# Attention loop of a two-layer gated cross-attention kernel: the quad of maxima moves behind the fourth score

### What is the reference?

```python
q = (query @ Wq.T + bq).reshape(B, S, H, D).transpose(0, 2, 1, 3)
k, v = ...                                              # the same from the context, 1444 keys
scores = einsum('bhqd,bhkd->bhqk', q, k) / sqrt(D)
scores = where(mask, scores, neg_inf)                   # layer 0 only
attention = softmax(scores, axis=-1)                    # layer 1: then times a gate per key
x = x + tanh(g) * (einsum('bhqk,bhkd->bhqd', attention, v) @ Wo.T + bo)
```

### Which lines change?

In both layers a tile's order becomes: two scores, value products, two scores, quad of maxima, `beside`. Before, layer 0 had the quad between the second score and the value products, and layer 1 between the third and the fourth score. `max_rows` (one tile of a batch) now comes after the fourth score. No other line changes.

```diff
                         scores(b, t, 0)
                         scores(b, t, 1)
-                        if quad and l == 0:
-                            max_quad(*quad)
                         if t >= 1:
                             weigh(b, t - 1)
                         elif b >= 1:
                             weigh(b - 1, KEY_TILES - 1)
                         scores(b, t, 2)
+                        scores(b, t, 3)
                         if t == ROW_SLOT and b < B - 1:
                             max_rows(b + 1)
-                        if quad and l == 1:
+                        if quad:
                             max_quad(*quad)
-                        scores(b, t, 3)
                         beside(b, t)
```

### What did one profiled run look like?

The page is one execution under the profiler, slowest core; times in us unless marked ns, Lnnn a source line. Parts: engine busy times, 40 slices in busy tenths (PEclk is TensorE's granted clock), DMA queues, the critical chain, the costliest instruction groups (busy, mean ns, idle before and its releaser), DMA issues.

```text
span 1069.7 us, 24592 instructions
## 1 busy us (share of the span) xinstructions
PE 912.3 (85%) x9812; PEld 631.5 (59%) x9812; DVE 749.6 (70%) x1420; ACT 579.7 (54%) x1214; POOL 309.6 (29%) x276
## 2 busy tenths in 40 slices
PE   4569899999999987699997679999999998842996
PEld 2126566666666654588885236566666656532885
DVE  6676677777676727589997966877877874042996
ACT  2305465665655575256664135777767767621664
POOL 2600202112112100167673501242234212002764
PEclk9558899999999998599998657999999998865999
DMA  6670404034032110376551620431342231016651
GB/s 152 113 160 2 101 13 113 30 85 112 30 85 47 40 32 2 89 213 170 163 152 25 159 58 1 113 95 48 86 112 57 58 85 32 1 18 133 166 160 54
DMA packets 49007, 90.01 MB, mean 84 GB/s; under 512 B 21816, under 2 KB 32252, under 8 KB 48892
## 3 DMA queue, kind: packets, MB, share of 16 engines
q1 hardware_dynamic: 48892, 88.44, 34.4%
HBM read 47.32 MB, written 1.75 MB: 46 GB/s over the span
## 4 chain that ended last, share of the span: by engine, by line
PE 59%; DVE 14%; ACT 9%; POOL 6%; issue 5%; DMA 4%; SPq 2%; POOLq 0%; DVEq 0%; ACTq 0%
PE ps L1167 20%; PE po L1188 15%; PE pm L1137 9%; POOL tmpf L771 6%; ACT probs L847 4%; PE ps L1171 4%; PE pc L1102 4%; PE pc L1115 3%; DVE vaug L533 3%; DVE qsel L524 3%; ACT qsel L941 3%; DMA routing<-vaug 2%; DVE mx_part L420 2%; DVE junk L423 2%; DVE junk L427 1%
## 5 line engine op out<-in xcount | busy, mean ns | idle before, releaser
L847 ACT ACTIVATE probs<-ps 121x400 f32<-121x400 f32 (+1 forms) x768 | 356.8, 503 | 211.7 <-PE ps L1171 126.0
L1167 PE MATMUL ps<-qst,kst 128*121 128x400 f32 (+3 forms) x768 | 318.9, 461 | 30.1 <-ACT probs L847 29.0
L420 DVE TENSOR_REDUCE mx_part<-pm 100x2 f32<-100x964 f32 x192 | 213.7, 1158 | 65.6 <-PE pm L1137 65.5
L1167 PEld LDWEIGHTS ps<-qst,kst 128*121 128x121 f32 (+3 forms) x768 | 141.9, 189 | 146.4 <-ACT probs L847 91.3
L1276 PE MATMUL pm<-qsel,qst 128*128 128x400 f32 x660 | 158.3, 363 | 39.8 <-DVE qsel L524 35.9
L423 DVE CUSTOM_DVE_ANT_0 junk<-pm,negq 100x964 bf16<-100x964 f32 x128 | 143.5, 1158 | 55.6 <-PE pm L1137 55.5
L1188 PE MATMUL po<-probs,vaug 121*32 121x100 f32 x6144 | 179.3, 259 | 1.5 <-ACT probs L847 1.5
L1188 PEld LDWEIGHTS po<-probs,vaug 121*32 121x32 f32 x6144 | 135.2, 113 | 55.1 <-ACT probs L847 32.0
L1137 PE MATMUL pm<-khi,qbd 32*100 32x482 f32 x768 | 129.5, 490 | 37.4 <-DVE mx_part L420 12.9
L1276 PEld LDWEIGHTS pm<-qsel,qst 128*128 128x128 f32 x660 | 122.2, 195 | 58.8 <-DVE qsel L524 57.9
L771 POOL TENSOR_TENSOR tmpf<-vaug,wb 128x400 f32<-128x400 f32 x55 | 68.4, 1243 | 220.3 <-DMA wb<-routing 160.6
(11 more groups left out here) (179 smaller groups left out, 893.3 us busy)
## 6 DMA issues: line engine op xcount, KB each, us to landing
kst<-khi SPq DMA_DIRECT2D x128, 180.5 KB, 4.0
wb<-routing SPq DMA_DIRECT2D x66, 200.0 KB, 3.7
ctxT<-in_ctxT SPq DMA_DIRECT2D x16, 722.0 KB, 4.2
kst<-klo SPq DMA_DIRECT2D x64, 180.5 KB, 4.0
wts<-in_experts SPq DMA_DIRECT2D x55, 192.0 KB, 3.7
wb<-routing SPq DMA_DIRECT2D x22, 400.0 KB, 4.1
qsel<-qhi SPq DMA_DIRECT2D x16, 100.0 KB, 2.4
kst<-kst SPq DMA_DIRECT2D x7, 180.5 KB, 3.4
```

Source lines behind the costliest of these rows:

```text
L420: ins = nc.vector.tensor_reduce(parts[:, 2 * i:2 * i + 2, j, x], bank, AX, ALU.max)
L847: nc.scalar.activation(probs[t % 2][0:r, g * GQ:(g + 1) * GQ], ps[0:r, n % 2, 0:GQ], ACT.Exp, scale=SCALE).then_inc(s["probs_ready"], 1)
L1167: mm = nc.tensor.matmul(ps[0:r, n % 2, 0:GQ], kst[b % 2][0:rows, g, t * KEY_TILE:t * KEY_TILE + r], qst[b % 2][0:rows, g * GQ:(g + 1) * GQ ...
```

### How long did it take before?

| | |
|---|---|
| median of 3 runs | 1071.58 us (1070.44 to 1077.63) |
| the profiled execution | span 1069.7 us |
| TensorE matmuls (PE) | 912.3 us busy, 85% |
| VectorE (DVE) | 749.6 us busy, 70% |
| ScalarE (ACT) | 579.7 us busy, 54% |
| chain that ended last | PE 59%, DVE 14%, ACT 9%, POOL 6%, issue 5%, DMA 4% |

### What happened to the run time?

New time over old: 0.9889, so faster.

The changed kernel takes 1059.82 us (median of 12 runs, 1054.65 to 1066.47) against 1071.77 us of the kernel before (12 runs). The ratio is 0.9889, 95% interval 0.9863 to 0.9915: 12 us, 1.1%, less.

The account below looks back on a forecast made before the run. The prediction took TensorE to set the attention loop's time, with a small gap per tile waiting for ScalarE. Savings of 8 us in layer 0 and some 5 in layer 1, together 12 to 13 off 1071.6, gave 1059 us, range 1049 to 1070.

Parts of the forecast that it names:

- The main cause: End of each tile: next scores wait for ScalarE, roughly 0.5 us in layer 0; the quad, 0.4 to 0.6 us, fills this.
- Layer 0, tiles without a chunk: Layer 0, about 43 tiles with a short or empty last slot: each gains about 0.3 us.
- Layer 0, tiles with a chunk: Layer 0, about 37 tiles whose chunk already covers the gap: each loses 0.1 to 0.2 us to an extra switch.
- Layer 1: Layer 1's loop: number of switches unchanged, about 0.15 us gained in 43 tiles, some 5 us.
- The way to slower: Quad stalls on VectorE's reductions, gap stays, 80 layer-0 tiles pay 0.2 us: about 1087 us; slower by over 1%: chance 0.08.

### Why was the prediction right?

The kernel before took 1071.8 us and the changed one 1059.8, 12 us or 1.1% less; 1059 had been forecast.

**The main cause.** At the end of each tile TensorE stood idle until ScalarE had taken the exponentials of the last two scores out of the two scores banks, and the quad of maxima, which needs none of them, now fills that gap. In tiles with no chunk of keys or values in the last slot, the distance from tile to tile fell from 3.43 to 3.13 us in layer 0 and from 3.01 to 2.71 in layer 1. Cutting the exponentials from 503 to 255 ns took the advantage away: old and new order both took 1040.9 us. In layer 0 the new order's batch took 41.7 us with either length, the old one's 42.3 and then 40.6.

**Layer 0, tiles without a chunk.** I had said 0.3 us off; it was 0.30, which I had reckoned as a wait of 0.5 less one switch of up to 0.2. That is an average of unequal tiles: the first tile of a batch, with nothing in its last slot, gained 0.60 us, others 0.13 to 0.47, and the tile with four transposes stayed at 3.5 us. That the average fits so well is partly luck.

**Layer 0, tiles with a chunk.** I had said 0.1 to 0.2 us lost to one more switch between whole-array matmuls and those on parts of it, and reckoned with 0.13 in 37 tiles. It was 0.19, and the program has 39 such tiles with a quad. With the quad moved elsewhere but still touching the value products nothing changed (42.4 us a batch against 42.3). With it apart from them, between two scores, chunk tiles took 3.81 us instead of 3.62, as in the changed kernel.

**Layer 1.** I had said 0.15 us off 43 tiles and nothing lost elsewhere, and both halves were off. (43 times 0.15 is 6.5; the forecast wrote 5.) Tiles without a chunk gained 0.30, twice as much. Tiles with a chunk lost 0.18. There ScalarE copies the chunk out ahead of the next exponentials, and the fourth score, which no longer has the quad ahead of it, waits for them (in one such tile it started 0.40 us behind the third, against 0.28 where nothing waits); with short exponentials these tiles took 3.18 against 3.17 us, with no loss. In its first batch the first five tiles ran at the lower clock in both kernels, and the first four of them gained 0.55 to 0.62 us each. That batch was 3.6 us shorter in the trace, but 1.8 us of this is one tile in which the full clock came back earlier. In other traces of either order this batch varies by some 2 us or more (45.5 to 47.8 us in the old order, 43.6 to 46.2 in the new), so part of the 3.6 us is chance.

**What the sum left out.** The gates that layer 1 needs are computed between batches 0 and 1 of layer 0, and ScalarE waits for them. With the gates moved to the end of the layer the changed kernel took 1051.6 us instead of 1059.8, and in the traces the batch behind them fell by 7.1 us. But most of that is not a loss by the new order. In the changed kernel TensorE waited 4.9 us there in one piece and then ran at a granted clock of 0.62; in the kernel before it waited 1.1 us, then 0.8 and 0.4 us more at the next quad, and ran at 0.67. Summed over the three tiles there, the gates cost the kernel before 5.3 us and the changed one 7.1, so the forecast lacked a loss of 1.8 us (0.5 by the traces of the two kernels with the new order in one layer only). That the kernel before would gain some 5 us by the same move is an estimate from its trace; it was not run.

**So the total was better than its terms.** Forecast were 8 us in layer 0 and 5 in layer 1. The traces show 4.8 and 8.5, together 13.3, over the seven batches that have quads; in the two profiled executions as a whole only 5.0 us of that is left, mostly since the last batch of layer 1, without quads, took 42.3 us at a clock of 0.67 instead of 37.1 us at 0.82. The changed kernel's profiled execution took 1066.5 us and its median is 1059.8, and whether the order has a part in that batch is open. With the new order in one layer only the kernel took 1062.5 us (layer 0, ratio 0.9915, 0.9876 to 0.9954) and 1064.1 us (layer 1, 0.9939, 0.9907 to 0.9972). Those intervals are too wide to settle the split, but they show that both layers gain. A term for layer 1 that was too small and losses in layer 0 that were too small or missing cancelled. The mechanism was as forecast; that the total came within 1 us of the forecast is luck.

**The way to slower** was the quad stalling on VectorE's reductions. It does not happen in the changed kernel, since a quad follows the last by a whole tile, 2.6 us or more, and the reductions take 2.3. It is real all the same. With the quad late in tiles without a chunk and early in the others, and also early in layer 0's tile with the transposes, two quads in layer 0 came 1.8 us apart, the second waited, and the kernel took 1082.7 us. Doing that in layer 1 alone, where more work lies between the two, with layer 0 in the new order throughout, gave 1054.1 us, and with the gates moved as well 1047.4.

### What carries over to other kernels?

Where an in-order engine waits once per round for a buffer that another engine empties, move work into that gap that needs nothing of it, and count what the work costs at its new place: a switch, neighbours that it used to shield, a consumer that gets its data later. Mixing two orders by tile gives more only where the distance between two uses of the same buffer stays longer than its consumer needs; look at the seam, not at the average tile. And when one engine reaches a rare step earlier than before, look at that step: the gain of a whole batch can be waited away there. Then read the same place in the kernel before as well: most of a stall that looks new may have been paid there in smaller pieces, as here 5.3 of 7.1 us.

### What did the runs show of the hardware?

Two stalls of TensorE cost more than their length. In the kernel that chose the quad's place by tile, behind a stall of two waits, 0.33 and 0.71 us, the granted clock was 0.53 over 3.63 us; in the changed kernel, behind a wait of 4.94 us, it was 0.62 over 6.83 us. Removing the latter shortened its batch by 7.1 us, of which the tile itself accounts for 5.0 and the tile behind it for most of the rest. It is not so each time: the same two waits of 0.33 and 0.71 us one batch earlier were followed by 7.6 us at full clock.

An operation of VectorE on 121x768 elements took 0.95 us in the kernel before and 2.12 in the changed one, with nothing changed in it. The stretch of that operation, before and then changed, shows GpSimd busy for none of it and then for all of it, and the DMAs at a share of 0.00 and then 0.63:

```profile
121.66:122.61 0.95, 0.95 (x8) 0.41 (x7) 0.95 (x3) 0.05 (x1) 0.00 (x0) 1.00 0.00 0
```

```profile
122.20:124.32 2.12, 0.00 (x0) 0.00 (x0) 2.12 (x3) 0.00 (x0) 2.12 (x3) 1.00 0.63 131
```

The last products of batch 0, which come earlier now, release GpSimd's work on the next queries, so that it overlaps the operation. The other traces agree. Wherever layer 0's quad stood late in the last tile and the gates were in their old place the operation took 2.10 to 2.41 us, and with the quad in one of its other places 0.95. With the gates moved to the end of the layer it took 1.27 us, with the DMAs at a share of 0.00 and GpSimd busy for 0.46 us of it:

```profile
364.20:365.47 1.27, 1.08 (x6) 0.73 (x7) 1.27 (x2) 0.81 (x3) 0.46 (x1) 1.00 0.00 0
```

So it can be slower with no DMA running, which speaks for GpSimd; neither was tried alone.
